# Layer 1 self-attention: another order of products, other engines for block-diagonal k, exponentials and masks

**Profile.** One profiled execution on the slowest core, in us unless ns is written; L12 is line 12 of the kernel. 1 busy time (PEld: TensorE's weight loads), 2 busy tenths in 40 slices (PEclk: granted clock), 3 DMA queues, 4 the chain that ended last, 5 costly groups with the idle time before them and its releaser, 6 DMA issues.

```text
span 230.1 us, 4362 instructions; the slowest of 8 cores (227.7 to 230.1 us)
## 1 busy us (share of the span) xinstructions
PE 215.1 (93%) x1698; PEld 176.7 (77%) x1698; DVE 132.9 (58%) x336; ACT 121.4 (53%) x265; POOL 34.4 (15%) x50
## 2 busy tenths in 40 slices
PE   7978989999999999999999999999999799989992
PEld 7966678879978968898995787557777599849581
DVE  0449976668679666404237829999940437044543
ACT  3453675637759954714463822066688532136663
POOL 3014920020000510091004005600000000000000
PEclk9999999999999999999999999999999999999999
DMA  5972699940000000113444434990000000000000
GB/s 141 278 163 51 240 362 333 316 168 1 0 3 0 0 3 0 29 39 58 72 71 68 66 59 136 312 287 3 3 3 3 1 0 4 0 0 3 0 0 18
DMA packets 9238, 18.95 MB, mean 82 GB/s; under 512 B 1946, under 2 KB 6402, under 8 KB 8706
## 3 DMA queue, kind: packets, MB, share of 16 engines
q1 hardware_dynamic: 9218, 18.68, 29.4%
HBM read 16.35 MB, written 0.10 MB: 72 GB/s over the span
## 4 chain that ended last, share of the span: by engine, by line
PE 66%; DVE 17%; DMA 5%; ACT 5%; issue 3%; POOL 2%; SPq 1%; DVEq 0%; POOLq 0%; ACTq 0%
PE ps L523 10%; PE ps L431 8%; PE ps L500 7%; PE ps L509 7%; DMA rawT<-in_ctxT 5%; PE ps L764 4%; PE ps L750 4%; DVE wide L1262 3%; PE ps L892 3%; PE ps L830 2%; PE ps L717 2%; PE ps L455 2%; PE ps L606 2%; PE ps L583 2%; PE ps L614 2%
## 5 line engine op out<-in xcount | busy, mean ns | idle before, releaser
L523 PE MATMUL ps<-pt,split 128*128 128x384 f32 (+5 forms) x144 | 35.9, 362 | 0.8 <-DVE pt L1283 0.8
L1006 ACT ACTIVATE pt<-ps 128x384 fp32r<-128x384 f32 (+5 forms) x48 | 23.6, 501 | 22.2 <-PE ps L509 22.1
L500 PE MATMUL ps<-split,qr 128*128 128x512 f32 (+3 forms) x117 | 32.2, 400 | 2.9 <-DVE qr L1242 1.5
L1283 DVE TENSOR_TENSOR pt<-ps,pt 128x384 fp32r<-128x384 f32 (+5 forms) x48 | 27.1, 569 | 11.7 <-ACT pt L1006 11.4
L1103 ACT ACTIVATE wide<-ps 128x400 f32<-128x400 f32 (+1 forms) x48 | 21.1, 505 | 15.8 <-PE ps L750 15.6
L1262 DVE CUSTOM_DVE_ANT_0 wide<-ps,bias 128x512 f32<-128x512 f32 (+3 forms) x39 | 24.6, 653 | 6.2 <-PE ps L500 6.2
L523 PEld LDWEIGHTS ps<-pt,split 128*128 128x128 f32 (+1 forms) x144 | 23.9, 189 | 4.6 <-DVE pt L1283 2.4
L509 PE MATMUL ps<-ident,wide 128*128 128x128 f32 (+1 forms) x156 | 25.0, 273 | 0.7 <-ACT wide L999 0.7
L1399 DVE TENSOR_REDUCE negmin<-ps 128x1 f32<-128x512 f32 (+5 forms) x42 | 24.9, 647 | 0.9 <-PE ps L717 0.8
L500 PEld LDWEIGHTS ps<-split,qr 128*128 128x128 f32 (+1 forms) x117 | 19.6, 185 | 6.9 <-DVE qr L1242 1.8
L509 PEld LDWEIGHTS ps<-ident,wide 128*128 128x128 f32 (+1 forms) x156 | 19.3, 137 | 5.3 <-issue 1.4
(11 more groups left out here) (222 smaller groups left out, 331.8 us busy)
## 6 DMA issues: line engine op xcount, KB each, us to landing
early<-in_gu SPq DMA_DIRECT2D x4, 688.0 KB, 9.7
early<-in_w SPq DMA_DIRECT2D x2, 1024.0 KB, 12.8
wqkv<-in_qkv SPq DMA_DIRECT2D x2, 768.0 KB, 15.8
split<-bias SPq DMA_DIRECT2D x32, 45.1 KB
early<-in_down SPq DMA_DIRECT2D x2, 640.0 KB, 11.8
early<-in_wq SPq DMA_DIRECT2D x1, 1024.0 KB, 6.1
early<-in_wo SPq DMA_DIRECT2D x1, 1024.0 KB, 9.5
wgate<-in_wgate SPq DMA_DIRECT2D x2, 512.0 KB, 10.1
```

Of the source, the lines that this page charges most:

```text
L500: last = pe.matmul(dst, w[:, col:col + m], v[:, k0:k1], start=i == 0, stop=i == 2)
L523: last = pe.matmul(ps[:, 6, 0:w], lh[0:kr, c, :], rh[0:kr, tt % RING, 0:w], start=c == 0 and i == 0, stop=c == CHUNKS - 1 and i == 2)
L1006: act.activation(pthi[0:kr, tt % RING, 0:w], ps[0:kr, 3 + tt % RING, 0:w], ACT.Copy).then_inc(a["pt_hi"], 1)
L1283: dve.tensor_tensor(ptlo[0:kr, tt % RING, 0:w], ps[0:kr, 3 + tt % RING, 0:w], pthi[0:kr, tt % RING, 0:w].bitcast(FP32), ALU.subtract).then ...
```

**Starting point.**

| | before |
|---|---|
| median of 3 runs | 231.75 us (231.64 to 254.85) |
| profiled execution, its own time | 232.13 us |
| profiled execution, span of its slowest core | 230.1 us |
| busy: TensorE, VectorE, ScalarE, GpSimd | 215.1, 132.9, 121.4, 34.4 us |
| chain that ended last, by engine | PE 66%, DVE 17%, DMA 5%, ACT 5% |
| granted TensorE clock, all eight cores | 0.994 to 0.998 |

**Task.**

```python
x = rms_norm(hidden_states, ln_in_w)
mixed = jnp.where(vm, x @ v_qkv, x @ l_qkv)      # vm: expert mask of the token
q, k, v = jnp.split(mixed, 3, axis=-1)
q, k, v = (heads(q, NH, HD), heads(k, NH, HD), heads(v, NH, HD))
q, k = apply_rotary(q, k, position_ids, l)
ctx = sdpa(q, k, v, causal=True)
ctx = ctx.transpose(0, 2, 1, 3).reshape(b, l, H)
attn_out = jnp.where(vm, ctx @ v_dense, ctx @ l_dense)
hidden_states = residual + attn_out
ci = rms_norm(hidden_states, ln_post_cross_w)
cq = heads(ci @ cq_w, NH, CHD)                   # cross attention follows
```

**Change tried.** q and k are formed in banks 4 and 6 and evicted apart. The rotation product moves ahead of the v product and of the causal bias of groups 2 and 3. Block-diagonal k is made by VectorE (groups 0, 2, 3) and ScalarE (group 1). All exponentials are taken head by head on ScalarE with the negated maximum as bias. The transposed probabilities of group 0 are evicted by VectorE. The masks of the experts are brought to tokens on the partitions by two small products, multiplied into the reciprocal sums before their transpose, and evicted by ScalarE. The fold products are spread over the exponentials. The dense product runs expert by expert, each behind its own input, and filler products are fewer. Renamed semaphores and the context around the edits are cut.

```diff
@@ -123,6 +123,7 @@
         rdn = sb("rdn", [P, 8])
         rec16 = sb("rec16", [P, 2, HEADS])
+        tokm = sb("tokm", [P, 2])
         diag = sb("diag", [P, 4, P])
         rbc = sb("rbc", [P, 512])
@@ -189,7 +190,7 @@
         ropd = flat[:, 4000:4400].rearrange("p (m t) -> p m t", m=4)
         vtok = flat[0:S, 5600:5600 + HEADS * 2 * HD1].rearrange("p (h d) -> p h d", h=HEADS)
-        sarec = flat[0:S, 800:800 + D]
+        sarec = flat[0:S, 800:800 + 2 * D].rearrange("p (e d) -> p e d", e=2)
         causal = flat[0:S, 6200:6200 + S]
         ident_r, causal_r = pt[0:S, 0, 0, 0:S], pt[0:S, 0, 0, S:2 * S]
...
@@ -624,64 +625,88 @@
             pe.wait_ge(load["qkv"], 32)
             for m in range(4):
-                last = dense(ps[:, 4, m * S:(m + 1) * S], experts(wqkv, m * P, (m + 1) * P))
-            last.then_inc(mm["qk"], 1)
-            ops = experts(wqkv, 2 * D, 3 * D)
-            dense(ps[0:S, 5, 0:D], [(v, w) for w, v in ops]).then_inc(mm["vt"], 1)
+                if m == 2:
+                    pe.wait_ge(cv_ok, 1)
+                last = dense(ps[:, 4 + 2 * (m // 2), m % 2 * S:(m % 2 + 1) * S], experts(wqkv, m * P, (m + 1) * P))
+                if m % 2 == 1:
+                    last.then_inc(mm["qk"], 1)
+
+            def causal_bias(n):
+                pe.matmul(ps[0:S, n, 0:4 * S], ident_r, causal_r.unsqueeze(1).to_broadcast([S, 4, S]),
+                          start=True, stop=False)
+
+            def fold(l, c):
+                last = pe.matmul(ps[:, 6 + l, 0:D], wmem[:, l, c, :], wgate[:, l, 2 + c, :], start=c == 0, stop=c == C - 1)
+                if c == C - 1:
+                    last.then_inc(fold_mm, 1)
             pe.wait_ge(sa_made, 1)
             pe.wait_ge(tok_std, 1)
-            for n in range(4):
-                pe.matmul(ps[0:S, n, 0:4 * S], ident_r, causal_r.unsqueeze(1).to_broadcast([S, 4, S]),
-                          start=True, stop=False)
+            causal_bias(0)
+            causal_bias(1)
             pe.wait_ge(ev["qk"], 2)
             pe.wait_ge(load["rot"], 48)
...
                 last = pe.matmul(ps[:, 4, m * S:(m + 1) * S], rot, qk[:, m, :], start=True, stop=True)
             last.then_inc(mm["rt"], 1)
+            for e, m in enumerate((vm, lm)):
+                pe.matmul(ps[0:S, 5, D + e:D + e + 1], m[:, :], ident[:, 0:1], start=True, stop=True)
+            dense(ps[0:S, 5, 0:D], [(v, w) for w, v in experts(wqkv, 2 * D, 3 * D)]).then_inc(mm["vt"], 1)
+            causal_bias(2)
+            causal_bias(3)
+            pe.wait_ge(rope, 3)
+            for n in range(4):
+                if n == KBD_ACT:
+                    pe.wait_ge(kbd_a, 4)
+                else:
+                    pe.wait_ge(kbd_v, 1 if n == 0 else n)
+                pe.matmul(ps[0:S, n, 0:4 * S], qk[:, n // 2, :], kbd[:, 4 * n:4 * n + 4, :], start=False, stop=True)\
+                  .then_inc(sa_s, 1)
+
+            def sa_transposes(n):
+                pe.wait_ge(sa_e, 4 * (n + 1))
+                for h in range(4):
+                    last = pe.transpose(ps[0:S, n, h * S:(h + 1) * S], sself[:, n, h * S:(h + 1) * S], ident[0:S, 0:S])
+                last.then_inc(sa_t, 1)
+
             pe.wait_ge(load["mem"], 64)
             pe.wait_ge(load["gate"], 32)
             pe.wait_ge(cv_ok, 2)
-            for l in range(2):
-                for c in range(C):
-                    last = pe.matmul(ps[:, 6 + l, 0:D], wmem[:, l, c, :], wgate[:, l, 2 + c, :],
-                                     start=c == 0, stop=c == C - 1)
-                last.then_inc(fold_mm, 1)
-            pe.wait_ge(rope, 3)
-            for n in range(4):
-                pe.wait_ge(kbd_ok if n < 2 else kbd_p, n % 2 + 1)
-                pe.matmul(ps[0:S, n, 0:4 * S], qk[:, n // 2, :], kbd[:, 4 * n:4 * n + 4, :], start=False, stop=True)\
-                  .then_inc(sa_s, 1)
-
-            keep_warm(8, 4)
-            for n in range(4):
-                pe.wait_ge(sa_e, EXPS[n])
-                for h in range(4):
-                    last = pe.transpose(ps[0:S, n, h * S:(h + 1) * S], sself[:, n, h * S:(h + 1) * S], ident[0:S, 0:S])
-                last.then_inc(sa_t, 1)
+            sa_transposes(0)
+            fold(0, 0)
+            fold(0, 1)
+            sa_transposes(1)
+            sa_transposes(2)
+            fold(1, 0)
+            sa_transposes(3)
             pe.wait_ge(ev["vt"], 2)
             for c in range(C):
-                if c == 1:
-
-                    pe.wait_ge(sa_rec, 1)
-                    for k in range(C):
-                        last = pe.transpose(ps[:, 5, k * S:(k + 1) * S],
-                                            sarec[:, k * P:(k + 1) * P],
-                                            ident[0:S, 0:S])
-                    last.then_inc(sa_rb, 1)
-                pe.wait_ge(sa_pt, 2 * c + 2)
-
+                if c == 0:
+                    pe.wait_ge(sa_pd, 1)
+                    pe.wait_ge(sa_pa, 1)
+                else:
+                    for e in range(2):
+                        pe.wait_ge(sa_rec, e + 1)
+                        for k in range(C):
+                            last = pe.transpose(ps[:, 5 * (1 - e), k * S:(k + 1) * S], sarec[:, e, k * P:(k + 1) * P],
+                                                ident[0:S, 0:S])
+                        last.then_inc(sa_rb, 1)
+                    pe.wait_ge(sa_pa, 3)
                 for i in range(2):
                     for q in range(QUADS):
...
                                          ptself[:, h // 4, (h % 4) * S:(h % 4 + 1) * S], start=i == 0, stop=i == 1)
             last.then_inc(sa_pv, 1)
-            keep_warm(6, 3)
-            pe.wait_ge(xe_l, 2)
+            fold(1, 1)
+            keep_warm(1, 3)
             pe.wait_ge(load["d1"], 32)
-            for m in range(C):
-                last = dense(ps[:, 2 + m, 0:S], experts(wdn1, m * P, (m + 1) * P))
+            for e in range(2):
+                pe.wait_ge(xe_l, e + 2)
+                for m in range(C):
+                    for c in range(C):
+                        last = pe.matmul(ps[:, 2 + m, 0:S], wdn1[:, e, c, m * P:(m + 1) * P], xe[:, e, c, :],
+                                         start=e == 0 and c == 0, stop=e == 1 and c == C - 1)
             last.then_inc(mm["d1"], 1)
@@ -808,7 +833,7 @@
             var(4)
             keep_warm(2, 5)
-            pe.wait_ge(xe_l, 3)
+            pe.wait_ge(xe_l, 4)
             pe.wait_ge(load["gu"], 64)
@@ -1063,11 +1088,15 @@
             norm(2, ACT.Exp, token=0)
             cv_out(1)
-            act.wait_ge(mm["qk"], 1)
             for half in range(2):
+                act.wait_ge(mm["qk"], half + 1)
                 act.activation(qk[:, 2 * half:2 * half + 2, :],
-                               ps[:, 4, 2 * S * half:2 * S * (half + 1)].rearrange("p (m t) -> p m t", m=2), ACT.Copy,
+                               ps[:, 4 + 2 * half, 0:2 * S].rearrange("p (m t) -> p m t", m=2), ACT.Copy,
                                scale=HD1 ** -0.5 if half == 0 else 1.0).then_inc(ev["qk"], 1)
+            act.wait_ge(rope, 3)
+            for h in range(4 * KBD_ACT, 4 * KBD_ACT + 4):
+                act.activation(kbd[:, h, :], qk[:, 2 + KBD_ACT // 2, :], ACT.Copy, scale=hmask8[:, h % 8:h % 8 + 1])\
+                   .then_inc(kbd_a, 1)
             act.wait_ge(mm["vt"], 1)
             act.wait_ge(sa_made, 2)
@@ -1075,20 +1104,26 @@
                 act.activation(vtok.rearrange("p (h i) d -> p h i d", i=2)[:, :, i, i * HD1:(i + 1) * HD1],
                                heads[:, :, i, :], ACT.Copy, scale=rtok[0:S, 0:1]).then_inc(ev["vt"], 1)
-            for l in range(2):
-                act.wait_ge(fold_mm, l + 1)
-                act.activation(wgate[:, l, 2, :], ps[:, 6 + l, 0:D], ACT.Copy).then_inc(fold_ok, 1)
+            act.activation(tokm[0:S, :], ps[0:S, 5, D:D + 2], ACT.Copy).then_inc(ev["vt"], 1)
             for n in range(4):
                 act.wait_ge(sa_x, n + 1)
-                if n >= 2:
-                    act.activation(sself[:, n, :], sself[:, n, :], ACT.Exp).then_inc(sa_e, 1)
-                    continue
                 for h in range(4):
                     act.activation(sself[:, n, h * S:(h + 1) * S], ps[0:S, n, h * S:(h + 1) * S], ACT.Exp,
                                    bias=rec16[0:S, 0, 4 * n + h:4 * n + h + 1]).then_inc(sa_e, 1)
-            for n in range(4):
+            for n in range(1, 4):
                 act.wait_ge(sa_t, n + 1)
-                act.activation(ptself[:, n, :], ps[0:S, n, 0:4 * S], ACT.Copy).then_inc(sa_pt, 1)
+                act.activation(ptself[:, n, :], ps[0:S, n, 0:4 * S], ACT.Copy).then_inc(sa_pa, 1)
+
+            def fold_out(l):
+                act.wait_ge(fold_mm, l + 1)
+                act.activation(wgate[:, l, 2, :], ps[:, 6 + l, 0:D], ACT.Copy).then_inc(fold_ok, 1)
+
+            fold_out(0)
+            for e in range(2):
+                act.wait_ge(sa_rb, e + 1)
```

(53 more changed lines are left out.)

**Outcome.** The edit saved 1.1% of the run time.

| | before | after |
|---|---|---|
| median | 231.93 us (6 runs) | 229.25 us (6 runs, 228.75 to 229.66) |
| profiled execution, its own time | 232.13 us | 229.52 us |
| profiled execution, span of its slowest core | 230.1 us | 227.5 us |

The ratio of after to before is 0.9889, with a 95% interval of 0.9861 to 0.9918. The change makes the kernel 1.1% faster, inside the 2% band. One of the six executions before, at 254.85 us, was in the chip's slower state; the ratio leaves it out, and without it the median before is 231.75 us and the difference 2.5 us.

What follows compares the result with a forecast made beforehand. The prediction took one serial chain of short steps across TensorE, VectorE and ScalarE as the bound. Gains of 1.1 + 0.4 + 0.7, about 2.2 us, with 1.9 us kept, gave 229.9 us, range 228.7 to 231.3 us.

Steps and rivals of the forecast that it cites:

- Rotation product first, rotated q and k 1.8 us earlier, scores 1.3 us earlier: Ahead of the scores: rotated q and k about 1.8 us earlier, TensorE at v and bias products, then scores, about 1.3 us earlier.
- Back-to-back scores through block-diagonal k off GpSimd, 0.4 us: At the scores: they run back to back, as block-diagonal k no longer comes from GpSimd, making up for 0.4 us.
- All sixteen exponentials on ScalarE are the cost: After the scores: sixteen exponentials take 4.24 us, against 2.12 plus two wide ones of 0.54, ending only about 1.1 us earlier.
- One probability copy less on ScalarE, 0.4 us: After the exponentials: three probability copies remain on ScalarE instead of four of 0.42 us, a gain of 0.4 us.
- Masks off VectorE and dense product by experts, 0.7 us: Reciprocal to dense product: no mask products on VectorE for the spread, dense product starts behind the first multiplication, gaining 0.7 us.
- A discount of 0.3 us for what follows: Behind the dense product: the serial work until cross attention keeps most of the 2.2 us, taken as 1.9 us.
- The clock as the way to a slower kernel: During the exponentials: fewer fillers, TensorE half idle; a clock fall would cost about 5 us, giving 235 us; slower by over 2%: 0.03.

Runs made afterwards that it cites:

- two kernels with the same masks: Changed kernel with masks put back on VectorE (ratio 0.9879); kernel before with rotation first, all exponentials on ScalarE, group 0's copy on VectorE, folds spread (0.9924).
- the front part alone: Kernel before with rotation product ahead of v product, q and k evicted apart, folds behind the scores replacing eight fillers: 229.61 us, ratio 0.9912.

**Why the prediction was right in its sum and wrong in several terms.**

The main cause of the gain (0.9889 of the time before) is that TensorE reaches the scores earlier, because the rotation product goes first and the weight folds no longer stand ahead of them. That alone is 1.75 of the 2.70 us by which the stage, from the first q/k product to the end of the dense product, shrank (20.84 to 18.14 us). The next part is VectorE, which has two subtractions less before the softmax reciprocal. All times here are from the first q/k product.

- **Rotation product first, rotated q and k 1.8 us earlier, scores 1.3 us earlier: right.** The rotated q and k came 1.77 us earlier, and the scores started 1.46 us earlier. With rotation first, split evictions, and the weight folds with their evictions moved behind the scores in place of eight fillers, and nothing else changed, the kernel before took 229.61 us (ratio 0.9912), and the stage was 1.75 us shorter. The prediction did not name the folds' part. With the folds alone put back ahead of the scores, the changed kernel took 233.16 us, and the reciprocal came 1.76 us later, which is as much as the whole front part had given. Rotation first with the folds left ahead of the scores was not run from the kernel before.
- **Back-to-back scores through block-diagonal k off GpSimd, 0.4 us: right.** The four groups of scores took 2.85 instead of 3.31 us from first to last. Between two kernels with the same masks, one with GpSimd's part as before and one without, the last score ended 0.41 us earlier and the reciprocal came 0.29 us earlier. They differ behind the scores too, so this is a reading of two traces; the edit was not put back alone.
- **"All sixteen exponentials on ScalarE are the cost", ending only 1.1 us earlier: this step failed.** They took 3.86 us instead of the 4.24 us forecast and ended 1.64 us earlier. The 1.1 us does not follow from the prediction's own terms either: 1.3 and 0.4 us less the 1.04 us added (4.24 against 3.20) is 0.7 us, and against the 3.99 us that the exponentials took before with their waits it is 1.45 us. Above all the prediction followed ScalarE, while VectorE set the pace before: its maxima, subtractions, sums and reciprocal ran in one row, and the reciprocal came 1.36 us after the last exponential. With two subtractions of 0.57 us gone it came 0.63 us after it, and 2.37 us earlier in all. With those exponentials put back, and fillers holding the clock, the stage was 0.94 us longer (230.18 us, ratio 0.9913). So the move is a gain of 0.94 us and no cost. It has no more to give: the last sum now begins as the last exponential ends.
- **One probability copy less on ScalarE, 0.4 us: not shown.** In the changed kernel ScalarE's last copy ends after 14.16 us, 0.18 us ahead of the spread reciprocals (14.34). By an estimate from the 0.47 us of a copy (1.41 us for three), a fourth would have made ScalarE the later one by some 0.2 to 0.3 us; no run moved the copy alone. On VectorE it must find its transposes ready: with the folds in one block ahead of them, VectorE idled 1.02 us, the stage was 0.55 us longer than with the front part alone, and the kernel took 231.37 us (ratio 0.9957).
- **Masks off VectorE and dense product by experts, 0.7 us: about half, and not by the masks.** The part from the reciprocal to the end of the dense product fell from 4.86 to 4.53 us. With the masks put back on VectorE it was 4.38 us and the whole stage 0.38 us shorter, so the mask edit costs time. What gained is the order of the dense product with one filler instead of six ahead of it; these two were not told apart. In the kernel before the fillers seem to have stood in the way: both inputs were ready after 18.49 us, and the dense product started after 18.92 us, behind the sixth.
- **A discount of 0.3 us for what follows: about right.** The stage shrank by 2.70 us and 0.5 us was lost again behind it on the slowest core. The forecast 229.9 us stands against 229.25 us because the stage gained 2.70 and not 2.2 us: 2.37 instead of 1.5 us up to the reciprocal, and 0.33 instead of 0.7 us behind it. That these two errors have opposite signs is luck.
- **The clock as the way to a slower kernel: not in the changed kernel, but real, and cheaper than forecast.** Its granted clock stayed at 1.00 through the stage, with TensorE busy 1.97 of the 2 us from 126 to 128 us of the span, where the prediction had it half idle. With the exponentials alone put back, it fell to the lower level (1.2 of 2.4 GHz), and the kernel lost its whole gain (ratio 1.0008). With five fillers in TensorE's wait it stayed at 1.00. The fall cost 1.6 us there and 2.0 us with the folds put back, not 5 us. The Trainium skill, in "TensorE: Matmul & The Clock Gate", Part 1, describes the clock as throttled by default, with TensorE's activity as what releases it. By that rule, the trace agrees for the kernel with and without the fillers.

The whole can be walked in four steps, each a kernel that was run. The front part with the folds takes 1.75 us off the stage. All exponentials on ScalarE, group 0's copy on VectorE and the folds spread take another 0.57 us. Block-diagonal k off GpSimd and the new end of the stage take 0.76 us. The masks in the reciprocals give 0.38 us back, which leaves 2.70 us. The second step is smaller than the 0.94 us above because it includes the copy: two subtractions of 0.57 us go off VectorE and one copy of 0.57 us comes on.

**What to carry to other kernels.**

Where several engines look busy, follow the chain to the engine whose work runs without a gap up to the join, and price a move by what it takes off that engine; here ScalarE got more work and the kernel got faster. Look also at how far behind the other engine is, for that is all that the move can give. An operation moved onto the pacing engine must find its operands ready, so what stands ahead of its producer on another queue has to be moved too. When fillers or small products are moved, look at the granted clock of the stretch behind them, on every core, since a later or sparser stretch can cost more than the move gives.

**What the runs showed of the hardware.**

- The granted clock fell in two ways. With the exponentials put back, TensorE had 0.47 us of work in the 2 us from 127 to 129, and the mean clock was 0.53 from 130 to 132. With the folds put back ahead of the scores, no wait was over 0.4 us and TensorE was busy 1.37 us in the 2 us from 128 to 130, all in transposes and value products, and the mean clock was 0.70 and then 0.50. The changed kernel, with fold products between the same transposes, had 1.68 us there and kept 1.00.
- It did not fall on every core: with the folds put back, cores 4, 5 and 7 show a mean over the span of 0.996 to 0.998 and the others 0.979 to 0.982. TensorE's work up to the fall was the same on all eight, 1.28 to 1.29 us in the stretch from 12 to 14 us after the first q/k product. The stage took 19.85 us on core 4 and 21.81 us on core 1.
- In the Trainium skill, "TensorE: Matmul & The Clock Gate", Part 4, transposes are said not to count as busy as other products do. The direction agrees with the kernel that kept only transposes there. No run here separates that from its lower busy time.
- VectorE's block-diagonal k for three groups, with GpSimd idle, took 0.57 us each. In the kernel before GpSimd made the other two groups, in 1.24 and 1.18 us. There VectorE's first took 0.58 us, and its second, begun at 123.5 us while GpSimd's first ran (123.06 to 124.30), took 1.23 us and ended 0.44 us after that one. The Trainium skill, in "SBUF — State Buffer", section "SBUF: two separate sides", tells of a port pair that VectorE and GpSimd take in turns, for a VectorE operation with two SBUF inputs. The trace agrees that they slow each other; by which port, no run here shows.
